# Decay exponents broadcast by DMA instead of one-hot matmuls, in a graph layer followed by a Mamba-2 block

### What does this kernel compute?

```python
x = x + gnn(layernorm(x), W, adj)            # x: 8 x 2048 x 128
x = x + mamba2(layernorm(x), ...)            # 4 heads of 64, state of 64, chunks of 128

def gnn(H, W, A):
    A_norm = relu((A + A.T) * 0.5)           # 2048 x 2048
    d = rsqrt(A_norm.sum(1))
    return relu((eye - d[:, None] * A_norm * d[None, :]) @ (H @ W))

def mamba2(x):                               # inner width 256
    z, xBC, dt = split(x @ W_in)
    xh, B, C = split(silu(causal_conv(xBC, 4 taps)))
    dt = softplus(dt + dt_bias)
    cum = cumsum(dt * -exp(A_log))           # per chunk and head
    L = exp(cum[l] - cum[s]) where s <= l, else 0
    Y_diag = (C B^T * L) @ (xh * dt)         # inside a chunk
    states = B^T (exp(cum[last] - cum) * xh * dt)
    Y_off = (C * exp(cum)) @ carried_state   # carried from chunk to chunk
    Y = (Y_diag + Y_off + D * xh) * silu(z)
    return rmsnorm(Y) @ W_out @ W_lin + b_lin
```

### What was edited?

The splitting into parts, the transpose of the parts and all one-hot matmuls go. The negated sums are transposed as they are (`turn`), copied out of PSUM (`rows_t`), stored as 16 rows of 128 in a DRAM tensor, and read back by DMA with the partitions repeated, into `Ex` and `Lx`, two chunks at a time. Both tiles have four slots now, where they had two. ScalarE forms |cum[l] - cum[s]| for each head in place, and then takes one Exp of the whole 128 x 512 tile of a chunk; the Exps of `Ex` are taken for two chunks at a time. Since the absolute value doesn't blank the upper triangle, VectorE multiplies the 128 x 128 product of C and B with a 0/1 triangle in PSUM (`masked`). The projections now alternate between two PSUM banks from the first group on. The calls of all engines are put in a new order.

```diff
-        Lx = room[:, at0:at0 + 2 * H * P].rearrange("p (a h l) -> p a h l", a=2, h=H)
+        Lx0 = room[:, at0:at0 + 2 * H * P].rearrange("p (a h l) -> p a h l", a=2, h=H)
         CE = room[:, at0 + 2 * H * P:at0 + 2 * H * P + 4 * P].rearrange("p (a j l) -> p a j l", a=2, j=2)
+        at0 += 2 * H * P + 4 * P
+        rows = room[0:16, at0:at0 + P]
+        v_dt, nab, e_dt = (room[:, at0 + P + 16 * i:at0 + P + 16 * (i + 1)] for i in range(3))
+        ch = room[:, at0 + P + 48:at0 + P + 96].rearrange("p (a b) -> p a b", a=3)
         CG = sb("CG", [P, 2, GT])
         Mx = sb("Mx", [P, 2, H, P])
-        below = sb("below", [P, P], BF16)
-        Ex = sb("Ex", [P, 2, 2, P])
+        Lx1 = sb("Lx1", [P, 2, H, P])
+        Lx = [Lx0[:, 0], Lx0[:, 1], Lx1[:, 0], Lx1[:, 1]]
+        Ex = sb("Ex", [P, 4, 2, P])
...
+            def turned_out(f):
+                sp.wait_ge(rows_done, f + 1)
+                sp.dma_start(turned[f, :, :], rows[:, :]).then_inc(rows_out, 16)
+
+            def slot_free(h, i, *sems):
+                if h > 0:
+                    for s in sems:
+                        sp.wait_ge(s, START[h - 1] + 2 * i + 2)
+
+            def decays_e(h, i):
+                sp.wait_ge(rows_out, 16 * h + 16)
+                slot_free(h, i, ce_done, state_done)
+                four = turned[h, :, :].rearrange("(c j hh) l -> hh c j l", j=2, hh=2)
+                for hh in range(2):
+                    sp.dma_start(Ex[hh * HD:(hh + 1) * HD, 2 * i:2 * i + 2, :, :],
+                                 over(four[hh, 2 * i:2 * i + 2, :, :], 0, HD)).then_inc(e_in[i][hh], 16)
+
+            def decays_l(h, i):
+                sp.wait_ge(rows_out, 16 * h + 16)
+                slot_free(h, i, m_done, xdd_done)
+                flat = turned[h, :, :].rearrange("(c r) l -> c (r l)", c=4)
+                sp.dma_start((Lx0, Lx1)[i].rearrange("p a h l -> p (a h l)"),
+                             over(flat[2 * i:2 * i + 2, :].rearrange("c m -> (c m)"), 0, P)).then_inc(l_in[i], 16)
+
+            def scaled_in(s):
...
+            turned_out(0)
+            decays_e(0, 0)
+            decays_l(0, 0)
+            scaled_in(0)
+            decays_e(0, 1)
+            decays_l(0, 1)
+            turned_out(1)
...
-                pool.wait_ge(e_exp, n + 1)
+                pool.wait_ge(e_exp, n // 2 + 1)
                 if c == 0:
                     for hh in range(2):
                         pool.wait_ge(cc_in[hh], 16 * h + 16)
                 wait(pool, mid_mm, n - 1)
-                g_.tensor_tensor(CE[:, cb, :, :], Ex[:, cb, :, :], over(CC[:, n * P:(n + 1) * P], 1, 2),
+                g_.tensor_tensor(CE[:, cb, :, :], Ex[:, n % 4, :, :], over(CC[:, n * P:(n + 1) * P], 1, 2),
...
-            def cum_t(f):
-
-                act.wait_ge(parts_mm, f + 1)
-                a_.activation(cumT[0:48, f, :], p_cumT[0:48, :], ACT.Copy).then_inc(cumT_done, 1)
+            def rows_t(f):
+
+                act.wait_ge(turn_mm, f + 1)
+                wait(act, rows_out, 16 * f)
+                a_.activation(rows[:, :], p_turn[0:16, :], ACT.Copy).then_inc(rows_done, 1)
...
-            def exp_e(h, c):
-
-                n, cb = START[h] + c, (START[h] + c) % 2
-                act.wait_ge(e_mm, n + 1)
-                wait(act, ce_done, n - 1)
-                wait(act, state_done, n - 1)
-                a_.activation(Ex[:, cb, :, :], p_e[:, 0:2 * P].rearrange("p (j l) -> p j l", j=2),
-                              ACT.Exp, scale=-1.0).then_inc(e_exp, 1)
+            def exp_e(h, i):
+
+                for hh in range(2):
+                    act.wait_ge(e_in[i][hh], 16 * h + 16)
+                own = Ex[:, 2 * i:2 * i + 2, :, :]
+                a_.activation(own, own, ACT.Exp, scale=-1.0).then_inc(e_exp, 1)
 
             def exp_l(h, c):
 
-                n, cb = START[h] + c, (START[h] + c) % 2
-                act.wait_ge(diff_mm, n + 1)
-                wait(act, m_done, n - 1)
-                wait(act, xdd_done, n - 1)
+                act.wait_ge(l_in[c // 2], 16 * h + 16)
                 for hh in range(H):
-                    ins = a_.activation(Lx[:, cb, hh, :], p_diff[:, hh * P:(hh + 1) * P], ACT.Exp, scale=-1.0,
-                                        bias=ncum[:, h, c * H + hh:c * H + hh + 1])
-                ins.then_inc(l_exp, 1)
+                    own = Lx[c][:, hh, :]
+                    ins = a_.activation(own, own, ACT.Abs, scale=-1.0, bias=ncum[:, h, c * H + hh:c * H + hh + 1])
+                ins.then_inc(diff_done, 1)
+                act.wait_ge(diff_done, START[h] + c + 1)
+                a_.activation(Lx[c], Lx[c], ACT.Exp, scale=-1.0).then_inc(l_exp, 1)
...
+            normed_t(3)
             silu_z(2, 1)
-            normed_t(3)
             silu_x(2, 0)
             silu_x(2, 2)
             silu_x(2, 1)
             exp_dt(3)
+            tap3(3, 0)
+            tap3(3, 1)
+            exp_e(2, 0)
             exp_l(2, 0)
-            exp_e(2, 0)
-            tap3(3, 0)
+            rows_t(3)
             exp_l(2, 1)
-            tap3(3, 1)
             square(1, 1)
             square(1, 0)
+            tap3(3, 2)
             exp_l(2, 2)
+            exp_l(2, 3)
             exp_e(2, 1)
-            tap3(3, 2)
-            exp_l(2, 3)
-            exp_e(2, 2)
-            cum_t(3)
-            exp_l(3, 0)
-            exp_e(2, 3)
             silu_x(3, 0)
-            silu_z(3, 0)
-            silu_z(3, 1)
             silu_x(3, 1)
             silu_x(3, 2)
+            exp_l(3, 0)
             exp_l(3, 1)
             exp_e(3, 0)
             square(2, 1)
             square(2, 0)
+            exp_l(3, 2)
+            exp_l(3, 3)
             exp_e(3, 1)
-            table(ACT.Exp, 5)
-            exp_l(3, 2)
-            table(ACT.Exp, 7)
-            table(ACT.Silu, 4)
-            exp_e(3, 2)
-            exp_l(3, 3)
-            exp_e(3, 3)
-            table(ACT.Silu, 6)
+            silu_z(3, 0)
+            silu_z(3, 1)
             square(3, 0)
             square(3, 1)
             square(4, 1)
             square(4, 0)
             square(5, 1)
             square(5, 0)
+            table(ACT.Silu, 6)
+            table(ACT.Silu, 0)
+            table(ACT.Exp, 7)
+            table(ACT.Exp, 5)
             table(ACT.Exp, 3)
             table(ACT.Exp, 1)
+            table(ACT.Silu, 4)
 
...
-            def cum_part(f, n):
-
...
-                if n == 1:
-                    ins = v_.tensor_tensor(res[:, :], cum, parts[:, 0, :], ALU.subtract)
-                elif n == 2:
-                    ins = v_.tensor_copy(parts[:, 1, :], res[:, :])
-                elif n == 3:
-                    ins = v_.tensor_tensor(parts[:, 2, :], res[:, :], parts[:, 1, :], ALU.subtract)
-                ins.then_inc(split if n < 3 else parts_done, 1)
+            def cums(f):
+
+                dve.wait_ge(cum_mm, f + 1)
+                wait(dve, turn_mm, f)
+                dve.wait_ge(consts_pool, 2)
+                v_.tensor_scalar(ncum[:, f, :], p_front[:, 32:48], -1.0, None, ALU.mult).then_inc(ncum_done, 1)
...
+            def masked(h, c):
+
+                n, cb = START[h] + c, (START[h] + c) % 2
+                dve.wait_ge(g_mm, n + 1)
+                g = p_tg[cb][:, 384:512]
+                v_.tensor_tensor(g, g, upper[:, :], ALU.mult).then_inc(mask_done, 1)
+
             def decayed_g(h, c):
 
                 n, cb = START[h] + c, (START[h] + c) % 2
                 dve.wait_ge(l_exp, n + 1)
-                dve.wait_ge(g_mm, n + 1)
+                dve.wait_ge(mask_done, n + 1)
                 wait(dve, mid_mm, n - 1)
-                v_.scalar_tensor_tensor(Mx[:, cb, :, :], Lx[:, cb, :, :], 1.0, over(p_tg[cb][:, 384:512], 1, H), ALU.min,
+                v_.scalar_tensor_tensor(Mx[:, cb, :, :], Lx[n % 4], 1.0, over(p_tg[cb][:, 384:512], 1, H), ALU.min,
...
-            def parts_t(f):
-                pe.wait_ge(parts_done, f + 1)
-                t_.transpose(p_cumT, parts[:, :, :].rearrange("p a b -> p (a b)"), identb[:, :]).then_inc(parts_mm, 1)
+            def turn(f):
+                pe.wait_ge(ncum_done, f + 1)
+                t_.transpose(p_turn, ncum[:, f:f + 8, :].rearrange("p a b -> p (a b)"), ident[:, :]).then_inc(turn_mm, 1)
...
-            def decay_e(h, c):
-
-                n = START[h] + c
-                wait(pe, e_exp, n)
-                if n == 0:
-                    pe.wait_ge(wc_done, 1)
-                pe.wait_ge(cumT_done, h + 1)
-                if n - SS_AFTER in OUT_START[1:]:
-                    pe.wait_ge(ss_done, OUT_START.index(n - SS_AFTER))
-                for j in range(2):
-                    ins = t_.matmul(p_e[:, j * P:(j + 1) * P],
-                                    minus[:, c * H + 2 * j:c * H + 2 * j + 2, :].rearrange("r h d -> r (h d)"),
-                                    cumT[:, h, :], start=True, stop=True)
-                ins.then_inc(e_mm, 1)
-
-            def decay_l(h, c):
-
```

(219 more changed lines are left out.)

484 lines of the change are left out of this document (197 added, 287 removed).

### What does the profiler show before the change?

The page is one execution under the profiler, slowest core; times in us unless marked ns, Lnnn a source line. Parts: engine busy times, 40 slices in busy tenths (PEclk is TensorE's granted clock), DMA queues, the critical chain, the costliest instruction groups (busy, mean ns, idle before and its releaser), DMA issues.

```text
span 179.2 us, 3490 instructions; the slowest of 8 cores (179.2 to 179.9 us)
## 1 busy us (share of the span) xinstructions
PE 157.2 (88%) x1016; PEld 100.5 (56%) x1016; DVE 133.2 (74%) x446; ACT 127.8 (71%) x318; POOL 77.0 (43%) x117
## 2 busy tenths in 40 slices
PE   0001699999999999999999999999999999999994
PEld 0000354665575464545546666645777768587784
DVE  0334665866879897333995899999999999979783
ACT  2142173799689595137699967998989897799943
POOL 8900222210452367020042346116677378649742
PEclk9999999999999999999999999999999999999999
DMA  3999999999999910000003000210000600031012
GB/s 48 293 299 338 304 299 323 312 328 306 320 343 278 306 48 0 0 0 0 0 4 88 0 2 5 62 26 0 4 0 4 148 0 4 2 90 58 5 58 61
DMA packets 11330, 21.34 MB, mean 119 GB/s; under 512 B 1200, under 2 KB 4528, under 8 KB 11312
## 3 DMA queue, kind: packets, MB, share of 16 engines
q1 hardware_dynamic: 11312, 21.12, 39.2%
HBM read 18.50 MB, written 1.05 MB: 109 GB/s over the span
## 4 chain that ended last, share of the span: by engine, by line
PE 58%; DVE 17%; DMA 14%; issue 4%; SPq 3%; ACT 2%; POOL 1%; POOLq 0%; DVEq 0%; ACTq 0%
PE bank L1362 23%; DMA work<-in_adj 14%; PE bank L1436 7%; DVE graph L972 6%; PE bank L1347 5%; PE bank L1497 3%; PE bank L1507 3%; PE bank L1541 2%; PE bank L1387 2%; DVE graph L1013 2%; PE bank L1461 1%; PE bank L1402 1%; PE bank L1463 1%; SPq L310 1%; PE bank L1483 1%
## 5 line engine op out<-in xcount | busy, mean ns | idle before, releaser
L1362 PE MATMUL bank<-graph,xd 128*128 128x512 f32 x128 | 62.7, 610 | 4.7 <-DVE xd L848 4.6
L1362 PEld LDWEIGHTS bank<-graph,xd 128*128 128x128 f32 x128 | 22.5, 196 | 22.6 <-issue 16.6
L526 ACT ACTIVATE graph<-graph 128x512 f32<-128x512 f32 (+7 forms) x26 | 19.8, 762 | 18.2 <-DVE graph L818 13.6
L374 POOL TENSOR_TENSOR rsd<-deg,half 128x1 f32<-128x1 f32 x16 | 10.2, 640 | 43.1 <-DVE deg L834 43.0
L972 DVE SCALAR_TENSOR_TENSOR graph<-graph,w_late 128x512 f32<-128x512 f32 x36 | 26.1, 759 | 0.1
L533 ACT ACTIVATE graph<-bank 128x512 f32<-128x512 f32 (+3 forms) x36 | 18.4, 522 | 8.7 <-PE bank L1347 8.6
L815 DVE TENSOR_TENSOR graph<-graph,work 128x768 f32<-128x768 f32 (+6 forms) x15 | 11.6, 777 | 12.9 <-DMA work<-in_adj 12.8
L1436 PE MATMUL bank<-xnT,w_late 128*128 128x512 f32 x40 | 21.1, 615 | 0.0
L614 ACT ACTIVATE graph<-bank,ncum 128x128 f32<-128x128 f32 x64 | 18.4, 383 | 2.7 <-PE bank L1463 1.8
L1347 PEld LDWEIGHTS bank<-ident,graph 128*128 128x128 f32 x120 | 14.2, 141 | 10.2 <-issue 8.0
L407 POOL TENSOR_TENSOR graph<-Ex,graph 128x256 f32<-128x256 f32 x16 | 11.9, 742 | 17.1 <-ACT Ex L604 11.0
(11 more groups left out here) (121 smaller groups left out, 342.7 us busy)
## 6 DMA issues: line engine op xcount, KB each, us to landing
graph<-in_adj SPq DMA_DIRECT2D x5, 448.0 KB, 11.6
work<-in_adj SPq DMA_DIRECT2D x5, 384.0 KB, 15.4
graph<-in_adj SPq DMA_DIRECT2D x5, 384.0 KB, 15.8
work<-in_adj SPq DMA_DIRECT2D x7, 256.0 KB, 10.3
work<-in_adj SPq DMA_DIRECT2D x4, 448.0 KB, 10.2
work<-in_adj SPq DMA_DIRECT2D x5, 320.0 KB, 14.7
graph<-in_adj SPq DMA_DIRECT2D x5, 320.0 KB, 13.7
graph<-in_adj SPq DMA_DIRECT2D x6, 256.0 KB, 6.4
```

The costliest lines, as they stand in the source:

```text
L526: a_.activation(cols, cols, ACT.Relu, accum_out=rsp[:, j, slot:slot + 1]).then_inc(relu_done, 1)
L1362: ins = t_.matmul(p_lap[q][:, :], xd[:, k, :], S_[:, k, q * LT:(q + 1) * LT], start=(k == 0), stop=(k == KT - 1))
```

### What were the times without the change?

| what | value |
| --- | --- |
| time, median of 3 runs | 182.19 us (181.76 to 182.28) |
| profiled execution | 181.87 us; its slowest core's span 179.9 us |
| busy in the page's span of 179.2 us | PE 157.2 (88%), DVE 133.2 (74%), ACT 127.8 (71%), POOL 77.0 (43%) |
| chain that ended last | PE 58%, DVE 17%, DMA 14%, issue 4%, ACT 2% |
| granted TensorE clock | full in every slice |
| DMA after 85 us | idle in most slices; the 128 KB transfers between SBUF tiles land after 2.4 us, the 256 KB stores after 2.5 us |
| the three last steps of `cum_part` and its first cast, 4 times each | 0.7 + 0.7 + 1.1 + 1.1 us busy |

### What was predicted before the run?

From about 85 us TensorE, VectorE and ScalarE were nearly full, the chain mostly TensorE's. Its removal would give back 7 us, of which VectorE and ScalarE let 2 to 3 us through: 179.8 us, range 175.5 to 184.0.

### Faster or slower?

Change in run time: +6.8%.

The kernel became slower: 194.4 us (median of 4 runs, 193.79 to 196.24) against 182.24 us before (181.76 to 182.48, 4 runs). The ratio is 1.068, with a 95% interval of 1.061 to 1.075. I had forecast 179.8 us, with 184.0 us as the upper end.

What follows compares the result with a forecast made beforehand.

Steps and rivals of the forecast that it cites:

- the 6 MB of transfers: Broadcasts from DRAM, 1.5 MB per group, about 6 MB in all, claimed to meet nearly idle queues.
- sums turn into decays in 6 to 8 us: Ahead of each group's first chunk: 6 to 8 us expected, a small transfer landing in 2.4 us; the order leaves that much.
- TensorE leaves the path and gives back its share: From about 85 us on: about 8% of 90 us, 7 us; VectorE and ScalarE let only 2 to 3 us through.
- The named rival: ScalarE, fullest, with waits after Abs and late group 3 decays, becomes the unbroken chain: 184.5 us; slower by over 0.3%: 0.30.
- The rival's late-transfer half: Part of the 184.5 us case: a decay transfer of 5 us or more ahead of group 3.
- the removed 16.7 us: TensorE's one-hot matmuls, 6.2 + 6.1 + 4.4 = 16.7 us of busy time, perhaps 10 us its own.
- the absolute value at about the price of the Exp: ScalarE keeps four operations a chunk, 18.4 us for 64; Abs should cost the same.
- the added Exps: ScalarE adds one Exp of 512 columns a chunk, 0.60 us each, 9.6 us in all.
- the masks: VectorE gets 16 masks of a 128x128 block read from PSUM, 0.30 us each, 4.8 us.
- the table loads: ScalarE, before the last squares: five fewer by the new call order, 1.28 us each, 6.4 us.

Runs made afterwards that it cites:

- fillers: Changed kernel with full broadcasts plus 24 constant matmuls of 384 columns ahead of the waits where TensorE stood idle: 194.7 us, ratio 1.068.

### Why was the prediction wrong?

Forecast: 179.8 us. Measured: 194.4 us, 12.2 us slower than before instead of 2.4 us faster.

**The main cause is the broadcasts' traffic.** I had written that the 6 MB of transfers meet nearly idle queues and that sums turn into decays in 6 to 8 us, as much as the order leaves. This step failed. The size was read as harmless from the mean load, but the transfers come in bursts of up to 1.5 MB, with the small transfers of C (128 KB each; TensorE's first matmuls of a group wait for one of them) in the same queue. In the first group of core 6 the decays came 13.3 us after the matmul of the sums, and ScalarE stood for the last 2.7 us of them:

```profile
87.37 0.39 PE L1430 MATMUL bank<-dA,upper 128*128 128x16 f32 x2 [0.18 <-DVE dA L962]
...
100.63 1.28 ACT L641 ACTIVATE graph<-graph,ncum 128x128 f32<-128x128 f32 x4 [2.74 <-DMA graph<-turned]
```

In this burst the two transfers of 512 KB landed after 8.9 and 9.7 us, and C after 8.8 and 10.0 us instead of 2.3 and 2.4 us. TensorE stood for C and for a copy that ScalarE makes behind the late decays. With the broadcasts cut to one partition and the compute engines' work kept, the kernel took 188.2 us: 6.2 of the 12.2 us come from the amount of data. When broadcasts of the same size were added to the kernel before, half of them right ahead of C in each group, it went from 182.2 to 200.1 us.

The Trainium skill, "DMA: Bandwidth & Descriptors", section "Anatomy of one DMA — SWDGE (gpsimd) path", fits a transfer that GpSimd issues with about 2.0 us plus bytes / 436 GB/s. By that a lone 512 KB would take an estimated 3.2 us. The transfers here are issued by SyncE; C's in the kernel before fit it all the same (2.3 us for 128 KB), while the 8 KB stores of the new kernel landed after 1.4 us, below the fixed part, and there the measurement decides. In the burst the 512 KB took about three times the estimate, and C about four times its 2.3 us.

**"TensorE leaves the path and gives back its share" failed as a step.** Matmuls with 16.7 us of busy time went, as forecast. TensorE's busy time as a whole fell by less, since they overlap their neighbours: with the broadcasts cut to one partition, on a core with a clock of 0.998, it was 149.2 us, against 156.3 to 157.2 us before: 7 to 8 us less, near the 7 us that I had counted as its share. But the kernel got none of it: what TensorE lost in work it spent standing, and three times on core 6 the granted clock then fell to half (2.4 to 1.2 GHz). It was busy 0.75 of 3 us from 147 to 150 us, waiting 2.7 us for C, and the next 3 us ran at 0.50. Not every such stand did this: from 165 to 168 us it was busy only 1.44 of 3 us and kept its clock. After a wait of 1.5 us for the squares at 180.6 us the rest of the kernel, 10 us, ran at half clock:

```profile
147.00:150.00 3.00, 0.75 (x4) 0.78 (x5) 2.90 (x7) 2.60 (x8) 3.00 (x3) 0.72 1.13 302
150.00:153.00 3.00, 2.73 (x12) 2.36 (x12) 2.24 (x7) 0.94 (x3) 0.69 (x2) 0.50 0.12 25
...
165.00:168.00 3.00, 1.44 (x24) 1.08 (x20) 2.10 (x6) 2.95 (x7) 3.00 (x4) 1.00 0.64 195
...
180.00:183.00 3.00, 1.51 (x16) 1.29 (x15) 2.70 (x9) 1.55 (x5) 1.29 (x2) 0.91 0.00 0
183.00:186.00 3.00, 3.00 (x23) 2.40 (x23) 0.98 (x5) 0.41 (x2) 0.70 (x1) 0.50 0.31 87
186.00:189.00 3.00, 3.00 (x16) 2.92 (x14) 1.17 (x5) 1.83 (x5) 0.55 (x1) 0.50 0.00 0
```

(the view by stretch of the kernel after: PE, PEld, DVE, ACT and POOL busy, then the granted clock, DMA share and GB/s). The wait at 180.6 us too goes back to a broadcast, by the chain that ended last:

```profile
172.78 4.73 DMA Ex<-turned
...
177.59 0.13 ACT Ex L634
...
178.24 1.28 ACT L627
...
182.12 1.51 PE bank L1504 x8
```

The last transfer for `Ex` goes out only when its slot is free, lands after 4.7 us, and ScalarE has that Exp, a table load and the SiLU of the gates behind it. Over the 40 core spans of five executions the span is about 183.6 us plus 0.95 times the clock time lost (span times one minus the mean clock, 5.4 us in the mean), and the slowest core sets the time. This is a line through correlated numbers, not a price: a core that stands longer can lose time by that and clock besides. The direct measurement is in the kernel with thin broadcasts (cut to one partition), where six constant matmuls in TensorE's waits brought the clock to 0.991 or more on every core of the profiled execution and the time from 188.2 to 186.2 us: 2.0 us. With the full broadcasts, fillers restored the clock to 1.000 and the time stayed at 194.7 us, so a full clock alone does not rescue the kernel while data come late.

**About 4 us stay unsplit.** With thin broadcasts and the clock restored the kernel still takes 186.2 us against 182.0 us. TensorE there waits for VectorE: at the skip (`D * xh`) of the chunk before, and for the sums of group 3. In the wait for these sums an estimated 2 us are two VectorE operations that ran long beside GpSimd (each about 1.0 us, see the end); no run took this away. The new order has these sums on TensorE ahead of the output matmuls of group 2's first chunk, where the kernel before had them behind. That they cause the 4 us is argued from the trace and not shown: putting them back behind the chunk, with ScalarE's order left as it was, took 193.9 us, because ScalarE then stood 8.6 us for their transpose with the next exponentials behind it.

**The named rival was not the cause.** I had named ScalarE, fullest after the change, at 184.5 us. Leaving out the 16 masks and the 16 added Exps gained 3.5 us with the full broadcasts (190.9 us) but 0.6 us without the traffic (187.6 us against 188.2 us), little more than the scatter of the runs. The rival's late-transfer half (5 us or more) did come true, for the first group and not only for the last, and at a far higher price than the 2.3 us that I gave it.

**What held:** the removed 16.7 us; the absolute value at about the price of the Exp (20.3 us against 18.4); the added Exps, 10.2 against 9.6 us; the masks, 4.3 against 4.8 us; the table loads from 80 us to the last squares, 9 instead of 14, the five fewer that I had counted. The sum of work was near and the time wrong by 14.6 us: the engines' work was not what the change moved most.

### What carries over to other kernels?

What a matmul spreads over the partitions on the spot, a transfer has to move at its full size, here 1.5 MB a group: before moving such data to DMA, add up the bytes of one burst, not the mean, and look at which small, urgent transfers share the queue. Where cheap matmuls fill TensorE's waits, count what is left when they go: here it gave nothing back, and part of the empty time came back as half clock. A longer way (through DRAM) also ties the orders of all engines together: here ScalarE, standing for late decays, held up a copy that had nothing to do with them.

### What did the runs show of the hardware?

- Sending the urgent C transfers first restored their 2.3 us and yet made the kernel 3.3 us slower (197.7 us): ScalarE then stood 4.5 us for the decays, and TensorE 4.3 us for a copy behind it.
- Two VectorE operations ran long while GpSimd multiplied the gates (core 6, after: GpSimd busy from 147.89 for 2.49 us). The timeline of VectorE:

```profile
148.03 1.16 DVE L962 TENSOR_TENSOR dA<-dtv,aneg 128x16 f32<-128x16 f32 x1
...
149.11 1.82 DVE L981 SCALAR_TENSOR_TENSOR graph<-graph,w_late 128x512 f32<-128x512 f32 x1
```

  The first took 0.17 us at most in the kernel before, the second has a median of 0.75 us. They are the last step of the step sizes and the operation behind it, next to group 3's sums, and both are equally long with thin broadcasts. The Trainium skill, "SBUF — State Buffer", section "SBUF: two separate sides", says that a VectorE operation with two SBUF inputs and a GpSimd operation that reads SBUF take turns on a shared pair of ports, for a whole instruction each. The trace agrees: both have two inputs in SBUF, and each is about 1.0 us too long. No run took GpSimd's operation away.
- The clock differs from core to core in one execution of the same program (0.944 to 0.990), where the kernel before had 0.997 to 1.000. Nearly equal waits can cost clock on one core and none on another. With thin broadcasts, core 1 (186.0 us, mean clock 0.972) and core 2 (182.6 us, 0.997) both waited 1.4 and 1.6 us at the sums of group 3 and their transpose. In the same stretch, core 1 first:

```profile
135.00:150.00 15.00, 11.21 (x73) 6.85 (x72) 14.06 (x41) 13.17 (x27) 6.54 (x7) 0.86 0.13 28
...
135.00:150.00 15.00, 11.01 (x92) 7.10 (x87) 14.06 (x41) 13.32 (x29) 7.17 (x8) 1.00 0.13 28
```

  The slowest core sets the time, so the metric pays for the core that lost its clock.
